# Ternary FFN: reciprocal roots of two row groups by a bit seed and Newton rounds on VectorE, between the chunks

**Profiler page.** One profiled execution on the slowest core, in us unless ns is written; L12 is line 12 of the kernel. 1 busy time (PEld: TensorE's weight loads), 2 busy tenths in 40 slices (PEclk: granted clock), 3 DMA queues, 4 the chain that ended last, 5 costly groups with the idle time before them and its releaser, 6 DMA issues. The chain is left out here.

```text
span 390.9 us, 6997 instructions; the slowest of 8 cores (383.8 to 390.9 us)
## 1 busy us (share of the span) xinstructions
PE 366.0 (94%) x2560; PEld 233.1 (60%) x2560; DVE 288.5 (74%) x489; ACT 216.9 (55%) x369; POOL 141.6 (36%) x136
## 2 busy tenths in 40 slices
PE   8997998999999999998999799997999999999986
PEld 8763456445445445456788577663746657455685
DVE  2555998578788785225757679599999999996953
ACT  1330361477777777873565746865556455587321
POOL 0027203999200000000556013266546465494300
PEclk9998999599999999999999999999999999999999
DMA  7685431340440000000860068646255663540010
GB/s 135 196 243 122 77 55 25 69 75 3 83 81 5 3 1 5 1 2 0 280 261 2 1 140 172 147 95 161 60 137 130 168 165 82 137 112 23 6 55 27
DMA packets 21789, 34.62 MB, mean 89 GB/s; under 512 B 5176, under 2 KB 12344, under 8 KB 21628
## 3 DMA queue, kind: packets, MB, share of 16 engines
q1 hardware_dynamic: 20572, 32.59, 33.7%
q0 software_dynamic: 768, 1.18, 1.5%
q10 hardware_dynamic: 416, 0.40, 0.5%
HBM read 14.96 MB, written 0.72 MB: 40 GB/s over the span
## 5 line engine op out<-in xcount | busy, mean ns | idle before, releaser
L669 ACT ACTIVATE a_probs<-psum 128x512 f32<-128x512 f32 (+2 forms) x160 | 79.0, 562 | 40.3 <-PE psum L739 20.4
L563 DVE TENSOR_REDUCE a_part_max<-psum 128x2 f32<-128x1024 f32 (+2 forms) x80 | 86.2, 1113 | 18.8 <-PE psum L739 12.4
L1364 ACT ACTIVATE arena<-psum 128x896 f32<-128x896 f32 (+4 forms) x48 | 38.9, 809 | 41.1 <-PE psum L1633 40.5
L1330 POOL TENSOR_TENSOR arena<-arena,keep_sb 128x128 f32<-128x128 f32 x64 | 50.8, 810 | 22.6 <-ACT arena L1386 22.6
L1454 DVE TENSOR_TENSOR arena<-arena 128x896 f32<-128x896 f32 (+6 forms) x52 | 48.2, 927 | 3.5 <-PE psum L1654 1.2
L1654 PE MATMUL psum<-arena,a_values 128*64 128x512 f32 (+7 forms) x256 | 41.1, 424 | 1.1 <-POOL arena L1330 1.0
L833 PE MATMUL psum<-a_probs,a_values 128*17 128x512 f32 (+3 forms) x384 | 41.7, 510 | 0.1
L729 PE MATMUL psum<-a_q,a_k 50*128 50x512 f32 (+3 forms) x192 | 37.6, 419 | 4.1 <-ACT a_probs L669 1.8
L1320 POOL TENSOR_TENSOR a_swapped<-a_swapped,sin 128x512 f32<-128x512 f32 x16 | 20.5, 1283 | 54.6 <-DVE a_swapped L1405 54.6
L1386 ACT ACTIVATE arena<-arena 128x896 f32<-128x896 f32 (+4 forms) x48 | 40.1, 838 | 0.0
L729 PE MATMUL psum<-a_k,a_q 48*128 48x512 f32 (+3 forms) x192 | 36.0, 414 | 3.1 <-DMA a_k<-a_kl 2.3
(11 more groups left out here) (193 smaller groups left out, 673.4 us busy)
## 6 DMA issues: line engine op xcount, KB each, us to landing
keys_hh<-a_k_high SPq DMA_DIRECT2D x26, 128.0 KB, 2.4
queries<-a_q_high SPq DMA_DIRECT2D x26, 128.0 KB, 2.4
a_raw<-w SPq DMA_DIRECT2D x3, 768.0 KB, 10.1
arena<-wq SPq DMA_DIRECT2D x1, 2048.0 KB, 12.5
a_wo<-wo SPq DMA_DIRECT2D x8, 256.0 KB, 3.9
queries<-a_q_low SPq DMA_DIRECT2D x13, 128.0 KB, 2.4
keys_la<-a_k_low SPq DMA_DIRECT2D x12, 128.0 KB, 2.4
rows<-x SPq DMA_DIRECT2D x4, 256.0 KB, 7.9
```

The costliest lines, as they stand in the source:

```text
L563: nc.vector.reduce_max(part_max[:, u % 2, s, :, pair:pair + per, qb], scores, AXIS.X).then_inc(free, 1)
L669: nc.scalar.activation(to[:, pair:pair + per, par, :], score_bank(c, par, per * (512 - q0)).rearrange("k (b n) -> k b n", b=per), ACT.Exp, ...
L1330: nc.gpsimd.tensor_tensor(part, part, keep[:, :].unsqueeze(1).broadcast_to([P, REP, OB]), ALU.mult).then_inc(masks_done, 1)
L1364: nc.scalar.activation(to, scores, ACT.Tanh, scale=1.0 / (30.0 * HD1 ** 0.5)).then_inc(tanhs_done, 1)
```

**Old kernel.**

| what | value |
|---|---|
| time, median of 3 runs (lowest to highest) | 397.87 us (394.36 to 400.94) |
| the profiled execution: its time, span of the slowest core | 392.74 us, 390.9 us |
| busy share of PE, DVE, ACT, POOL | 94%, 74%, 55%, 36% |
| PE busy in 184-190, 190-196, 196-202, 202-208, 208-214, 214-220, 220-226 us (of 6.00) | 5.33, 5.57, 6.00, 6.00, 5.74, 4.64, 5.07 |
| granted TensorE clock in those stretches | 1.00 in each |
| PE busy of 4.00, and granted clock, in 62-66, 66-70, 70-74 us | 3.23, 1.00; 3.64, 0.73; 4.00, 0.50 |
| L71, var_eps (128x4 add) x7: shortest, median, longest | 168, 170, 971 ns |
| L86, rstd (128x4 reciprocal) x7, median | 178 ns |
| L79, root x7, median; ACT table load | 206 ns; 1283 ns |
| mean granted clock of the cores | 0.978 to 0.996 |

**Reference program.**

```python
def _layernorm(x, axis=-1, eps=1e-05):
    m = jnp.mean(x, axis=axis, keepdims=True)
    v = jnp.var(x, axis=axis, keepdims=True)
    return (x - m) / jnp.sqrt(v + eps)
...
    def ternary_quant(w):
        s = jnp.mean(jnp.abs(w))
        q = jnp.clip(jnp.round(w / s), -1.0, 1.0) * s
        return w + jax.lax.stop_gradient(q - w)
...
    h1 = jnp.einsum('bsd,hd->bsh', x, w1q)
    h3 = jnp.einsum('bsd,hd->bsh', x, w3q)
    g = jax.nn.silu(h1) * h3
    return jnp.einsum('bsh,dh->bsd', g, w2q)
...
x = x + _L0_attn_ref(_layernorm(x, axis=-1), ...)
x = x + _L0_ffn_ref(_layernorm(x, axis=-1), L0_ffn_w1, L0_ffn_w3, L0_ffn_w2)
x = x + _L1_attn_ref(_layernorm(x, axis=-1), ...)
x = x + _L1_ffn_ref(_layernorm(x, axis=-1), ...)
```

**Change tried.** For the two row groups of this stage the root on ScalarE and the reciprocal on VectorE give way to a chain on VectorE: two integer operations make a first guess from the bits of the variance, and three rounds of four operations refine it, each waiting for the one before. Group 1 of this stage's own norm: the statistics move from ahead of chunk 0 to after it, all 14 operations come after chunk 1, the normalising after chunk 2, the transposes ahead of chunk 4 instead of chunk 2, and the high and low parts after chunk 3 instead of chunk 1. Group 0 of the next norm in block 1: the guess after chunk 1, a round after each of chunks 2, 3 and 4, and the normalising after chunk 4 instead of chunk 2.

```diff
+RSQRT_SEED, RSQRT_ROUNDS = 0x5f3759df, 3
...
+def seed_rows(nc, dve, rows, group):
+
+    tiles = rows["slices"][group]
+    variance, scratch, guess = rows["var_eps"][:, tiles], rows["std"][:, tiles], rows["rstd"][:, tiles]
+    dve.wait_ge(rows["measured"], 3 * group + 3)
+    rounds = Chain(dve, rows["rounds"])
+    rounds.link(nc.vector.tensor_scalar(scratch.bitcast(I32), variance.bitcast(I32), 1, None, ALU.logical_shift_right))
+    rounds.link(nc.vector.tensor_scalar(guess.bitcast(I32), scratch.bitcast(I32), -1, RSQRT_SEED, ALU.mult, ALU.add))
+
+
+def refine_rows(nc, dve, rows, group, nth):
+
+    tiles = rows["slices"][group]
+    variance, scratch, guess = rows["var_eps"][:, tiles], rows["std"][:, tiles], rows["rstd"][:, tiles]
+    rounds = Chain(dve, rows["rounds"], 2 + 4 * nth)
+    rounds.link(nc.vector.tensor_tensor(scratch, guess, guess, ALU.mult))
+    rounds.link(nc.vector.tensor_tensor(scratch, scratch, variance, ALU.mult))
+    rounds.link(nc.vector.tensor_scalar(scratch, scratch, -0.5, 1.5, ALU.mult, ALU.add))
+    rounds.link(nc.vector.tensor_tensor(guess, guess, scratch, ALU.mult))
+    if nth == RSQRT_ROUNDS - 1:
+        dve.sem_inc(rows["std_ready"], 1)
+        dve.sem_inc(rows["rstd_ready"], 1)
...
-        SECOND_TURN = 1
+        SECOND_TURN = 3
...
             def _(dve):
-                for t in range(TT // 2, TT):
-                    measure_rows(nc, dve, rows, t)
                 nc.vector.memset(zeros[:, :].bitcast(FP32), 0.0).then_inc(zeros_set, 1)
                 nc.vector.tensor_tensor(scale_out, scales[:, 1:2], scales[:, 2:3], ALU.mult).then_inc(scale_ready, 1)
-                invert_rows(nc, dve, rows, 1)
-                normalise_rows(nc, dve, rows, 1, xn)
...
+                        if i == 0 and c == 0:
+                            for t in range(TT // 2, TT):
+                                measure_rows(nc, dve, rows, t)
+                        if i == 0 and c == 1:
+                            seed_rows(nc, dve, rows, 1)
+                            for nth in range(RSQRT_ROUNDS):
+                                refine_rows(nc, dve, rows, 1, nth)
+                        if i == 0 and c == 2:
+                            normalise_rows(nc, dve, rows, 1, xn)
                         if i == 0 and c == SECOND_TURN:
                             low_rows(nc, dve, rows, 1, NORM_BANKS)
-                        if i + 1 == BLOCKS and c == NORM_ROOT:
-                            invert_rows(nc, dve, next_rows, 0)
+                        if i + 1 == BLOCKS and c == NORM_ROOT - 1:
+                            seed_rows(nc, dve, next_rows, 0)
+                        if i + 1 == BLOCKS and NORM_ROOT <= c < NORM_ROOT + RSQRT_ROUNDS:
+                            refine_rows(nc, dve, next_rows, 0, c - NORM_ROOT)
+                        if i + 1 == BLOCKS and c == NORM_ROOT + RSQRT_ROUNDS - 1:
                             normalise_rows(nc, dve, next_rows, 0, xn)
...
             def _(act):
-                root_rows(nc, act, rows, 1)
...
                         round_more(act, n)
-                        if i + 1 == BLOCKS and c == NORM_ROOT:
-                            root_rows(nc, act, next_rows, 0)
```

More of the change, by code:

```diff
@@ L8 @@
 ALU = mybir.AluOpType
+I32 = mybir.dt.int32
 ACT = mybir.ActivationFunctionType
@@ L49, in row_norm @@
     rows = dict(zip(("stats", "mean_var", "var_eps", "std", "rstd"), tensors), xh=xh, xl=xl)
-    for n in ("measured", "std_ready", "rstd_ready", "rows_ready", "turned", "high_ready", "low_ready"):
+    for n in ("measured", "rounds", "std_ready", "rstd_ready", "rows_ready", "turned", "high_ready", "low_ready"):
         rows[n] = ctx.enter_context(nc.semaphore(f"{name}_{n}"))
```

**Forecast.** The prediction took TensorE to bound the feed-forward stage. It summed 4.4 + 2 (first site) + 1.4 (second site) = 7.8 us, added 1 for the clock, and forecast 406.5 us, range 400 to 412.

**After the run.** Slower: a run takes 2.4% more time than it did.

| what | before | after |
|---|---|---|
| time, median | 396.12 us | 406.68 us |
| ratio to before, 95% interval | 1 | 1.0242 (1.0174 to 1.0311) |
| profiled execution: its time, span of the slowest core | 392.74, 390.9 us | 403.48, 401.7 us |
| the feed-forward stage, from its first up projection to the first matmul of the next stage, mean of 8 cores (lowest to highest) | 42.1 us (42.06 to 42.09) | 53.9 us (53.1 to 54.3) |
| from there to the end of the core's span | 163.9 to 164.5 us | 163.9 to 164.4 us |

The median after lies between two undisturbed executions of 403.48 and 403.57 us and two of a slower state of the chip, of 409.79 and 438.86 us; the ratio compares the undisturbed ones alone (393.53 and 394.36 us before). The change made the kernel 2.4% slower; the interval leaves open whether it is more or less than 2%.

A forecast was written before the change was run, and what follows sets the result against it.

The forecast's parts named there:

- TensorE bounds the stage and no slack takes the delay up: Feed-forward stage: TensorE is busy almost without a gap from 184.7 us on, so what delays it delays the end.
- First site, place and arithmetic: Transposes moved to the fifth chunk: rows ready at 199.6, transposes done at 200.7, plus 4.4 us with no slack behind.
- First site, GpSimd: Chain of 14 operations, five of a form seen blocked by GpSimd's subtract: up to 4 us longer, 2 taken.
- Second site: Block 1: rounds and normalising on VectorE outweigh ScalarE's saved loads and root; last chunk's product starts 1.4 us later.
- The clock: A TensorE stall of 4 to 8 us may bring the clock to its lower level; 1 us added.
- The way to the other side: Chains hide in VectorE's waits, TensorE does not wait; only 2.8 us of loads and root and 0.9 of stalls count: 394.5 us.

**Why the prediction was right, and which of its terms were mis-sized.**

The main cause of the loss is that the change makes TensorE, which bounds this stage, wait for VectorE. At the first site, the second group of rows of the feed-forward stage's own norm, the rows are normalised only behind two chunks, 14 chained operations and a third chunk, and GpSimd's casts and subtracts hold three of the 14. TensorE waited 7.4 to 8.5 us there, and the stage took 53.9 us instead of 42.1; with the first site alone changed it took 52.3. The second site is the first group of rows of the next norm, made in the stage's second block. The kernel took 406.68 us (before 396.12), in a forecast range of 400 to 412 around 406.5. The direction and both sites were foreseen; three of the four terms were too small and the first too large, and the sum of 7.8 us (with 1 for the clock, 8.8) stood against 11.8 us in the stage. That the median came within 0.2 us of the forecast is luck. The forecast added 8.6 us to a time before of 397.87 us; the two fastest executions of the change (403.48 and 403.57 us) lie 9.6 us above those of the kernel before (393.53 and 394.36), and the stage itself grew by 11.8. In the profiled executions 1.4 us of that was hidden, as the slowest core came out of the stages ahead that much earlier.

**TensorE bounds the stage and no slack takes the delay up.** Right. TensorE was idle for all of the six microseconds from 196 us in the slowest core's trace, and from the end of the stage to the end of the span each core took 163.9 to 164.5 us, before and after alike.

**First site, place and arithmetic: 4.4 us.** Right in kind, some 0.6 us too large in size. With GpSimd's work held back until the rows were normalised, the rows were ready 14.5 us into the stage, where the forecast had 14.9 (its own parts add up to 199.4 us, it took 199.6). The wait was 4.19 us and the fifth chunk's up projection began at 16.2 us (184.12 to 200.30), where the forecast had 16.0 (184.67 to 200.7). But 0.77 us of that is the slow clock, which the forecast priced apart: from the first transpose to the up projection it was 1.62 us instead of 0.85. Against the 11.66 us of before the delay is 4.52 us, and 3.75 without the clock. It is about half place and half arithmetic. With the same chain standing where root and reciprocal stood, and GpSimd held back too, the wait was still 2.54 to 2.57 us, and the stage took 44.9 us: 2.8 more than before for the chain itself, and 2.7 to 3.0 less than the 49.5 us with the chain behind two chunks (in which the second site has 1.6 to 1.9). Both differences hold some of the lower clock.

**First site, GpSimd: 2 us, up to 4.** The mechanism was right, the size was not: GpSimd took 4.3 us in the slowest core's chain (operations of 1.66, 0.94 and 2.19 us instead of 0.17), and holding its work back until the rows were normalised gave 4.4 us of the stage (49.5 instead of 53.9). The prediction saw one such block in the trace before, a 128x4 add of 0.97 us that ended with GpSimd's subtract, and priced half of what the two subtracts of 2.4 us could do. It also took only the operations with one tensor input, five of the 14, as exposed. The longest block, 2.19 us, fell on a multiply of two different SBUF tensors. The Trainium skill, GPSIMD Engine Reference, section "8. Key points", has GpSimd share its SBUF interfaces with VectorE, in "contention with DVE instructions in a 2-port perf mode or with two SBUF inputs"; the multiply agrees with its second half. Whether the first half holds for the two integer operations, which read one tensor and were held too, no run here shows. Neither the products of gate and up nor the low parts, which read PSUM and one SBUF tensor, were lengthened beside GpSimd: a low part took 0.69 us at 190.88, inside a subtract from 190.74 to 193.13.

A rival, that the long operations were slow by their integer form or their semaphores, fell: the same operations took 0.16 to 0.17 us when GpSimd was held back. And the hold-up is not a matter of the chain alone. Where the chain was clear of GpSimd and the normalising was not, the normalising took 6.31 or 6.32 us on each core (GpSimd released at the chain's end) or up to 6.87 (chain at the front) instead of 1.37. The Trainium skill, SBUF — State Buffer, section "Terms", calls the pair of ports that the two engines arbitrate for an exclusive lock, held for the full instruction, at which the loser blocks; the ends of the long operations of the chain in the traces, 0.01 to 0.03 us behind those of GpSimd's instructions, agree.

**Second site: 1.4 us.** Right in kind, a little small: alone it made the stage 1.9 us longer. The forecast followed the last chunk's product, which came 1.1 us later (39.2 us into the stage instead of 38.1). What TensorE waited for were the normalised rows, and it began their transposes 1.5 us later (39.3 instead of 37.9); behind them the granted clock was lower on all eight cores (0.91 over 215 to 235 us, 1.00 before), and what that cost was not measured apart. ScalarE was rid of two table loads of 1.28 us and a root, but the wait that ended last at the block's end was that for VectorE, which now carries rounds and normalising in front of the last chunk. TensorE waited 2.84 to 2.86 us at the transposes. In the whole time the loss is not seen (ratio 0.9987, 0.9946 to 1.0028).

**The clock: 1 us.** Too small. Filling most of the first wait with 7 us of matmuls on zeros kept the transposes behind it at 1.09 us instead of 1.97, and the stage was 1.7 us shorter, for the first site alone. In the change the granted clock was low behind the second wait as well, 0.72 over 232 to 238 us on the slowest core. Together the terms as measured, 3.75 + 4.4 + 1.9 + 1.7 = 11.75 us, come to the 11.8 us by which the stage grew.

**The way to the other side,** that the chain hides in VectorE's waits and only ScalarE's gain counts, was rightly held unlikely: with either site changed alone the stage was longer, by 10.2 and 1.9 us. (By its own parts, 397.87 - 2.8 - 0.9, that way leads to 394.2 us and not to the 394.5 that was forecast for it.)

Not tried: the statistics and normalising left at the head with only the root moved, and a chain of fewer rounds.

**What to carry to other kernels.**

Where an engine is the bound, a step that it waits for is best finished with as little in front of it on the other engines as can be: with GpSimd out of the way, moving the same 14 small operations from behind two chunks to the front was worth 2.7 to 3.0 us of the stage, as much as the operations themselves cost there (2.8). Before work is put on VectorE, look in the timeline for what GpSimd does at that moment. Shifting one engine by 2 us may move a third step into GpSimd's work, and holding GpSimd back until the wrong step only moves the block (a stage of 54.7 us, against 49.5 with the right step). Relief of an engine that ends no wait on the path, here ScalarE's table loads, bought nothing.

**What the runs showed of the hardware that was not expected.**

- Operations of 128x4 on VectorE, 0.16 to 0.17 us alone, took 1.66, 0.94 and 2.19 us beside GpSimd; the last is a multiply of two SBUF tensors. The normalising, four operations of 128x256, took 6.31 us in one kernel and up to 6.87 in another instead of 1.37.
- A wait of TensorE of 2.54 to 2.57 us left the clock at its upper level on three cores and was followed by the lower one on five, in one execution of one kernel; the stage differed by 1.2 us. Behind waits of 4.2 us all eight cores had the lower level. The length of the wait alone does not decide it: behind the second site's wait of 2.83 to 2.88 us the lower level came on all eight cores of the change, and on one of eight where GpSimd had been held back until the rows were normalised (0.93 over 214 to 240 us on that core, 1.00 on the others).
- Behind the chain's last operation, where two semaphores are raised by separate instructions, VectorE lay idle for 0.25 to 0.32 us before its next operation; between chained operations it was 0.03 to 0.04.
